# A two-layer graph network on one core: the message layer's second product with both weight parts side by side, and its first product in two PSUM banks

## The chip, the cores and the metric

The kernel runs on one core of one Trainium2 chip. The metric is the device time of one execution in microseconds (us). Between executions of one kernel the times differ by some tenths of a per cent.

## The reference, cut to what matters

There are 625 nodes with 256 features and 20625 edges sorted by their target node. Two message layers run one after the other. The change touches only the first one:

```python
e   = relu(edge_feat @ We1 + be1) @ We2 + be2        # per edge: 256 -> 512 -> 256
msg = relu(node_feat[src] + e)
out_h = segment_sum(msg, dst)                        # 625 nodes
out = relu(((1 + eps) * node_feat + out_h) @ Wn1 + bn1) @ Wn2 + bn2
```

The second layer (a gated message from 64 edge features, again summed over the edges of a node) and the layer norms behind each layer are not touched.

## The kernel before, in words

The edges are cut into 41 blocks of 512 edges (4 tiles of 128), the last one with 2 tiles. The first layer is a software pipeline over steps: in step b, TensorE makes the first product of block b (`h_mm`), the second product of block b-1 (`z_mm`), and adds the messages of block b-2 into a window of the node sums (`scatter`). Steps 1 to 4 are written out, steps 5 to 32 are 14 rounds of a loop with two steps each, steps 33 to 42 are written out again. In steps 35 to 42 the node work of the layer's end (`n1`, `n2`, transposes, node products) is put between these pieces. There is no scheduler: each engine executes the order of the code, and semaphores tie the engines together.

Every matrix value is kept as a high part and a rest (h and l), and a product is the sum of three: high by high, high by rest, rest by high. So `h_mm` is 4 chunks m of 128 hidden features, each 6 matmuls of 512 columns; chunk m goes to `bank[m]`, that is PSUM banks 0 to 3. `z_mm` makes for each of 4 tiles 12 matmuls of 256 columns (4 slices k, three passes), two tiles to a bank, in bank 4 (pair c=0) and bank 5 (pair c=1).

What the others do in step b, in their order:

- ScalarE: `relu` of pair 1 of block b-2's messages; then for each chunk m of block b two reads of the bank, `hh` (high part, L450) and `hf` (full value, L453), and the second one reports the bank as free (`h_evac`); `relu` of pair 0 of block b-1; the high part `xh` of the edge features two blocks ahead (`hi`, L421); and a small one for the second layer (L429).
- VectorE: the rests `rf` and `low` of the messages (L951 `rest0`, L957 `low0`), the rest `hl` of each chunk (L934), the add of the gathered node rows to the second product (`m0`, L943), a one-hot mask (L899), and the add of a window into the node sums (L920).
- GpSimd: issues the gathers of block b's node rows, then computes the rest `xl` of the edge features two blocks ahead (L366, after ScalarE's `hi`), then a rest for the second layer (L373).

In ScalarE's step the relu stands ahead of the chunks:

```python
if second:
    relu(b - 2, q, 1)
...
if inside(b):
    for m in range(KH):
        h_chunk(b, q, m)
```

Of the kernel before, what the change touches and what calls it, by code (L numbers as in the profile page):

```python
# [23 lines left out]
F32 = mybir.dt.float32  # L24
# [8 lines left out]
P = 128  # L33
# [65 lines left out]
def gnn_two_layers(nc, x, xT, src, dst, dst_first, efT, eaT, We1, be1, We2, be2, Wn1, bn1, Wn2, bn2, eps,  # L99
                   W1, b1, W2, b2, Wg, bg, gamma, beta, out):  # L100
    with ExitStack() as ctx:
# [19 lines left out]
        w2_raw = sb("w2_raw", [P, KD, D])  # L121
        wp_raw = sb("wp_raw", [P, 2 * D])
        we1 = [sb(f"we1_{n}", [P, KD, HID], F32R) for n in "hl"]
        we2 = [sb(f"we2_{n}", [P, KH, D], F32R) for n in "hl"]
        w2 = [sb(f"w2_{n}", [P, KD, D], F32R) for n in "hl"]
        wp_hi = sb("wp_hi", [P, 2 * D], F32R)
        wp = sb("wp", [P, 2 * D], F32R)
# [34 lines left out]
        def upper(words):  # L162
# [34 lines left out]
        low_count = sb("low_count", [1, 1])  # L197

        low_banks = [ctx.enter_context(nc.psum_tensor(f"bank{i}", [P, 512], F32)) for i in range(2)]
        u_banks = ctx.enter_context(nc.psum_tensor("u_banks", [P, 1024], F32))  # L200
        high_banks = [ctx.enter_context(nc.psum_tensor(f"bank{i}", [P, 512], F32)) for i in range(4, 8)]
        bank = low_banks + [u_banks[:, 0:512], u_banks[:, 512:1024]] + high_banks


        s_we1, s_we2, s_w2, s_wp = two("s_we1_"), sem("s_we2"), sem("s_w2"), sem("s_wp")
# [4 lines left out]
        xb2_ready, prep, base_ps, off_ps, flag_ready = sem("xb2_ready"), sem("prep"), sem("base_ps"), sem("off_ps"), sem("flag_ready")  # L210

        L = [{n: sem(f"{n}_l{k}") for n in
              ("hi_done", "lo_done", "h_mm", "h_evac", "hl_done", "z_mm", "window_mm", "m_done", "relu_done", "rest_done", "mp2_done",
               "oh_done", "acc_done", "u_mm", "rh_done", "rl_done",
               "gate_in", "gate_done", "seeded", "summed", "all_summed")} for k in range(2)]
        e_loaded, e_stored, e_hi, e_lo = two("e_loaded"), two("e_stored"), sem("e_hi"), sem("e_lo")
# [14 lines left out]
        def all_gathered(b, half):  # L231

            return 64 * half + 16 * tiles_of(b)

        def sums_at(k, u):

# [175 lines left out]
        def _(act):  # L412
# [30 lines left out]
            def h_chunk(b, q, m):  # L443

                n = KH * b + m
                act.wait_ge(L[0]["h_mm"], n + 1)
                if at_least(b, 2):
                    act.wait_ge(L[0]["z_mm"], 2 * (b - 1))
                e = tiles_of(b) * P
                nc.scalar.activation(hh[:, q, m, 0:e], bank[m][:, 0:e], ACT.Relu, bias=be1c[:, m:m + 1])  # L450
                if m >= 2 or at_least(b, 1):
                    act.wait_ge(L[0]["hl_done"], n - 1)
                nc.scalar.activation(hf[:, m % 2, 0:e], bank[m][:, 0:e], ACT.Relu, bias=be1c[:, m:m + 1]).then_inc(L[0]["h_evac"], 1)  # L453

            def relu(b, q, c):

# [90 lines left out]
        def _(pe):  # L547
# [24 lines left out]
            def h_mm(b, q, chunks=range(KH)):  # L572

                pe.wait_ge(L[0]["hi_done"], b + 1)
                pe.wait_ge(L[0]["lo_done"], b + 1)
                e = tiles_of(b) * P
                for m in chunks:
                    if at_least(b, 1):
                        pe.wait_ge(L[0]["h_evac"], KH * (b - 1) + m + 1)
                    passes = [(k, w, v) for k in range(KD) for w, v in ((0, xh), (0, xl), (1, xh))]  # L580
                    for n, (k, w, v) in enumerate(passes):
                        mm = nc.tensor.matmul(bank[m][:, 0:e], we1[w][:, k, m * P:(m + 1) * P], v[:, q, k, 0:e],  # L582
                                              start=(n == 0), stop=(n == len(passes) - 1))
                    mm.then_inc(L[0]["h_mm"], 1)

            def z_mm(b, q):

                if not at_least(b, 1):
                    pe.wait_ge(hi_w, 3)
                    pe.wait_ge(lo_w, 3)  # L590
                pe.wait_ge(L[0]["hl_done"], KH * (b + 1))
                for c in range(pairs_of(b)):
                    if at_least(b, 1):
                        pe.wait_ge(L[0]["m_done"], 2 * (b - 1) + c + 1)
                    for t in (2 * c, 2 * c + 1):
                        passes = [(k, w, v) for k in range(KH) for v, w in ((hh, 0), (hh, 1), (hl, 0))]
                        for n, (k, w, v) in enumerate(passes):
                            mm = nc.tensor.matmul(bank[4 + c][:, (t % 2) * D:(t % 2 + 1) * D], v[:, q, k, t * P:(t + 1) * P],  # L598
                                                  we2[w][:, k, :], start=(n == 0), stop=(n == len(passes) - 1))
                    mm.then_inc(L[0]["z_mm"], 1)  # L600

            def n1(m):
# [77 lines left out]
            def layer0(gen):  # L680
                def step(b, half, q):
                    if inside(b):
                        h_mm(b, q)
                    if isinstance(b, int) and not gen:
                        nodes_behind_h(b)
                    if inside(b - 1):
                        z_mm(b - 1, 1 - q)
                    if isinstance(b, int) and not gen:
                        nodes_behind_z(b)
                    if not inside(b - 1) and gen:  # L690
                        keep_warm(WARM_DRAIN, bank[3])
                    if inside(b - 2):
                        scatter(0, b - 2, q, gen)
                run_steps(pe, step, NBLK + 1, first=1, pairs=PAIRS if gen else PAIRS - 3)
                if gen:
                    for m in range(KH):
                        n1(m)
                    for t in range(HEAD_TILES):
                        n2(t)
                    for t in range(HEAD_TILES):  # L700
                        x1_t(t)
                    for t in range(HEAD_TILES - 1):
                        node_products(t)
# [129 lines left out]
        def _(dve):  # L833
# [99 lines left out]
                    dve.wait_ge(L[0]["z_mm"], 2 * (b - 1))  # L933
                nc.vector.tensor_tensor(hl[:, q, m, 0:e], hf[:, m % 2, 0:e], hh[:, q, m, 0:e].bitcast(F32), ALU.subtract).then_inc(L[0]["hl_done"], 1)  # L934

            def m0(b, half, q, c):

                dve.wait_ge(L[0]["z_mm"], 2 * b + c + 1)
                if c == 0:
                    dve.wait_ge(gathered[0][q], all_gathered(b, half))  # L940
                    if at_least(b, 2):
                        dve.wait_ge(L[0]["summed"], b - 1)
                nc.vector.tensor_tensor(mf[:, q, 2 * c:2 * c + 2, :], bank[4 + c][:, :].rearrange("p (t d) -> p t d", t=2),  # L943
                                        xg[:, q, 2 * c:2 * c + 2, 0:D], ALU.add).then_inc(L[0]["m_done"], 1)

            def rest0(b, q, c):

# [101 lines left out]
            def layer0(gen):  # L1049
                def step(b, half, q):  # L1050
                    second = inside(b - 2) and pairs_of(b - 2) == 2
                    if second:
                        rest0(b - 2, q, 1)
                    if inside(b):
                        hl_chunk(b, q, 0)
                    if second:
                        low0(b - 2, q, 1)
                    if inside(b):
                        for m in range(1, KH):
                            hl_chunk(b, q, m)  # L1060
                    if isinstance(b, int) and not gen:
                        nodes_behind_hl(b)
                    if inside(b - 1):
                        hb = half - (q == 0)
                        if not gen:
                            one_hot(0, b - 1, 1 - q, gen)
                        m0(b - 1, hb, 1 - q, 0)
                        rest0(b - 1, 1 - q, 0)
                        if pairs_of(b - 1) == 2:
                            m0(b - 1, hb, 1 - q, 1)  # L1070
                        low0(b - 1, 1 - q, 0)
                    if inside(b - 2):
                        if gen:
                            scatter_all(0, b - 2, q)
                        else:
                            add_window(0, b - 2, q, gen)
                    if isinstance(b, int) and not gen:
                        if b == NODE_STEP - 1:
                            head_inputs(HEAD_BLOCK)
                        nodes_behind_add(b)  # L1080
                if gen:
                    link(nc.vector.memset(mv[:, :, :], 1.0))
                    link(nc.vector.memset(stats[:, :, :], 1.0))
                    nc.vector.memset(low_count[:, :], 0.0).then_inc(ln, 1)
                    nc.vector.memset(low_first[:, :], 0.0).then_inc(ln, 1)
                run_steps(dve, step, NBLK + 1, first=1, pairs=PAIRS if gen else PAIRS - 3)
                if gen:
                    head_inputs(NBLK * NWIN)
                    for m in range(KH):
                        r1(m)  # L1090
                    ln_moments(range(HEAD_TILES))
                    ln_scaled(range(HEAD_TILES), 3)
                    for t in range(HEAD_TILES):
                        x1_copied(t)
                    for t in range(HEAD_TILES - 1):
                        products_out(t)
                dve.wait_ge(L[0]["acc_done"], NBLK * (NWIN if gen else 1))
# [175 lines left out]
```

## Time and profile before

| what | us |
|---|---|
| median of 3 runs (range) | 832.01 (831.04 to 835.13) |
| the profiled execution's own time | 833.9 |
| its span, first to last instruction | 832.1 |
| first layer, first to last matmul of the second product (starts) | 26.3 to 518.5 |

One execution was profiled. Its time stands 0.2% above the median of the three runs. In the rows below a matmul's recorded duration is longer than the distance to the next matmul, since matmuls overlap in the engine; the distance between starts is what one of them costs. The granted clock is a share of TensorE's full speed.

### The profile page before, as it was taken

The numbers are of one execution on the slowest core, as the hardware profiler recorded it, in microseconds if no ns is written. First come the engines' busy times: TensorE is split into PE (matmuls) and PEld (weight loads), VectorE is DVE, ScalarE is ACT, GpSimd is POOL, SyncE is SP. The second block draws the span as 40 slices with busy tenths as digits, with TensorE's granted clock in tenths as the row PEclk, the third lists the DMA queues.
The fourth block names the chain that finished last, engine by engine and source line by source line (L and its number), as shares of the span: only waits on it lengthen the run. The fifth ranks groups of instructions, "written<-read, shape, count | busy, mean of one in ns | idle before, by whom it ended". The sixth has DMA issues, their size and how long they took to land.

```text
span 832.1 us, 19750 instructions
## 1 busy us (share of the span) xinstructions
PE 790.1 (95%) x6908; PEld 721.9 (87%) x6908; DVE 638.2 (77%) x965; ACT 461.0 (55%) x721; POOL 503.7 (61%) x417
## 2 busy tenths in 40 slices
PE   6899999999999999999999999879999999999991
PEld 5789899989998999899988898669999999899990
DVE  5398776777677767776776666349999999999995
ACT  4377665666566566656665553225555555555541
POOL 3577766676667666766674641266777766677710
PEclk9999999999999999999999999999999999999996
DMA  4884433443444344334433222176776676666621
GB/s 155 259 233 144 129 108 111 139 120 102 124 139 117 104 126 139 113 99 135 139 117 94 62 82 75 48 205 201 212 215 201 205 211 203 192 205 214 209 59 33
DMA packets 63705, 120.16 MB, mean 144 GB/s; under 512 B 9979, under 2 KB 31589, under 8 KB 63670
## 3 DMA queue, kind: packets, MB, share of 16 engines
q0 software_dynamic: 20864, 63.89, 27.1%
q1 hardware_dynamic: 42374, 55.82, 21.3%
q8 instruction: 20, 0.33, 0.2%
q14 instruction: 15, 0.12, 0.0%
q10 hardware_dynamic: 432, 0.00, 0.0%
HBM read 106.50 MB, written 13.18 MB: 144 GB/s over the span
## 4 chain that ended last, share of the span: by engine, by line
PE 85%; DMA 5%; DVE 4%; issue 3%; POOL 1%; SPq 0%; ACT 0%; DVEq 0%; ACTq 0%; POOLq 0%
PE bank L598 26%; PE bank L582 13%; PE u_banks L582 12%; PE bank L790 12%; PE bank L566 6%; PE bank L758 4%; PE u_banks L777 3%; PE bank L760 2%; PE bank L762 2%; PE u_banks L778 2%; DMA xg<-ptab,src_all 2%; POOL xg L357 1%; DMA be2b<-in_be 1%; DMA xtab<-yn 1%; DMA xg<-xtab,src_all 1%
## 5 line engine op out<-in xcount | busy, mean ns | idle before, releaser
L357 POOL DMA_INDIRECT xg<-ptab,src_all x162 | 178.7, 1103 | 81.4 <-issue 41.6
L357 POOL DMA_INDIRECT xg<-xtab,src_all x162 | 177.3, 1094 | 55.5 <-issue 39.0
L598 PE MATMUL bank<-we_h,hh 128*128 128x256 f32 x648 | 182.5, 282 | 0.3 <-DVE mf_gate L943 0.3
L598 PE MATMUL bank<-we_h,hl 128*128 128x256 f32 x648 | 181.1, 280 | 0.0
L598 PE MATMUL bank<-we_l,hh 128*128 128x256 f32 x648 | 180.7, 279 | 0.0
L366 POOL TENSOR_TENSOR xl<-raw,xh 128x1024 fp32r<-128x1024 f32 (+1 forms) x40 | 94.6, 2364 | 120.7 <-ACT xh L421 120.7
L934 DVE TENSOR_TENSOR hl<-hf,hh 128x512 fp32r<-128x512 f32 (+1 forms) x164 | 115.4, 708 | 57.6 <-ACT hf L453 57.3
L459 ACT ACTIVATE mf_gate<-mf_gate 128x512 f32<-128x512 f32 x81 | 51.2, 632 | 138.8 <-DVE mf_gate L943 138.5
L598 PEld LDWEIGHTS bank<-we_h,hh 128*128 128x128 f32 x648 | 121.3, 187 | 2.8 <-issue 1.4
L598 PEld LDWEIGHTS bank<-we_l,hh 128*128 128x128 f32 x648 | 121.8, 188 | 2.0 <-issue 0.7
L598 PEld LDWEIGHTS bank<-we_h,hl 128*128 128x128 f32 x648 | 121.6, 188 | 0.0
L957 DVE TENSOR_TENSOR low<-rf 128x512 bf16<-128x512 f32 x81 | 106.7, 1317 | 0.1
L943 DVE TENSOR_TENSOR mf_gate<-bank,xg 128x512 f32<-128x512 f32 x81 | 56.0, 691 | 55.3 <-PE bank L598 53.3
L511 ACT ACTIVATE hh<-bank 128x512 fp32r<-128x512 f32 (+1 forms) x82 | 48.7, 594 | 79.5 <-PE bank L762 79.5
L951 DVE TENSOR_TENSOR rf<-mf_gate 128x512 f32<-128x512 f32 x81 | 69.3, 856 | 28.6 <-ACT mf_gate L459 28.6
L790 PE MATMUL bank<-w_h,hh 128*128 128x256 f32 x324 | 90.1, 278 | 0.5 <-ACT bank L520 0.5
L790 PE MATMUL bank<-w_h,hl 128*128 128x256 f32 x324 | 90.0, 278 | 0.0
L790 PE MATMUL bank<-w_l,hh 128*128 128x256 f32 x324 | 90.0, 278 | 0.0
L582 PE MATMUL bank<-xh,we_h 128*128 128x512 f32 (+1 forms) x164 | 67.9, 414 | 8.6 <-issue 3.5
L450 ACT ACTIVATE hh<-bank,be1c 128x512 fp32r<-128x512 f32 (+1 forms) x82 | 56.0, 682 | 36.0 <-PE bank L582 33.5
L520 ACT ACTIVATE bank<-b2b 128x512 f32<-128x512 f32 x81 | 48.7, 602 | 39.4 <-DVE mf_gate L1158 35.2
L582 PE MATMUL bank<-xl,we_h 128*128 128x512 f32 (+1 forms) x164 | 64.3, 392 | 0.0
(146 smaller groups left out, 2052.9 us busy)
## 6 DMA issues: line engine op xcount, KB each, us to landing
raw<-in_efT SPq DMA_DIRECT2D x40, 512.0 KB, 3.9
eparts<-ex SPq DMA_DIRECT2D x80, 128.0 KB
xh<-eparts SPq DMA_DIRECT2D x40, 256.0 KB
er<-in_eaT SPq DMA_DIRECT2D x80, 64.0 KB
xg<-xtab,src_all POOLq DMA_INDIRECT x162
xg<-ptab,src_all POOLq DMA_INDIRECT x162
wn<-in_Wn SPq DMA_DIRECT2D x2, 512.0 KB
ptab<-mf_gate SPq DMA_DIRECT2D x4, 250.0 KB
```

Source lines behind the costliest of these rows:

```text
L357: nc.gpsimd.indirect_dma_start(xg[:, q, t, 0:width], None, table, bass.IndirectOffsetOnAxis(ap=src_all[:, b * TPB + t:b * TPB + t + 1].bit ...
L366: nc.gpsimd.tensor_tensor(xl[:, q, :, 0:e], raw[:, q, :, 0:e], xh[:, q, :, 0:e].bitcast(F32), ALU.subtract).then_inc(L[0]["lo_done"], 1)
L450: nc.scalar.activation(hh[:, q, m, 0:e], bank[m][:, 0:e], ACT.Relu, bias=be1c[:, m:m + 1])
L459: nc.scalar.activation(mf[:, q, tiles, :], mf[:, q, tiles, :], ACT.Relu).then_inc(L[0]["relu_done"], 1)
L566: mm = nc.tensor.matmul(sums_at(k, u)[:, f * WIN:(f + 1) * WIN], part, onehot[:, u, t, :], start=(t == 0 and n == 0), stop=(t == tiles_of( ...
L582: mm = nc.tensor.matmul(bank[m][:, 0:e], we1[w][:, k, m * P:(m + 1) * P], v[:, q, k, 0:e], start=(n == 0), stop=(n == len(passes) - 1))
L598: mm = nc.tensor.matmul(bank[4 + c][:, (t % 2) * D:(t % 2 + 1) * D], v[:, q, k, t * P:(t + 1) * P], we2[w][:, k, :], start=(n == 0), stop= ...
L790: mm = nc.tensor.matmul(bank[4 + c][:, (t % 2) * D:(t % 2 + 1) * D], lhs, rhs, start=False, stop=(n == len(passes) - 1), skip_group_check= ...
L934: nc.vector.tensor_tensor(hl[:, q, m, 0:e], hf[:, m % 2, 0:e], hh[:, q, m, 0:e].bitcast(F32), ALU.subtract).then_inc(L[0]["hl_done"], 1)
L943: nc.vector.tensor_tensor(mf[:, q, 2 * c:2 * c + 2, :], bank[4 + c][:, :].rearrange("p (t d) -> p t d", t=2), xg[:, q, 2 * c:2 * c + 2, 0: ...
L951: nc.vector.tensor_tensor(rf[:, q, tiles, :], m, upper(m), ALU.subtract).then_inc(L[0]["rest_done"], 1)
L957: nc.vector.tensor_tensor(low[:, q, tiles, :], rf[:, q, tiles, :], upper(rf[:, q, tiles, :]), ALU.subtract).then_inc(L[0]["mp2_done"], 1)
```

## The change

The two parts of We2 are stored side by side, so that `hh` meets both in one matmul of 512 columns, and `hl` meets the high part in a second one of 256 columns. A tile now fills a bank of its own, and the second product takes banks 2 to 5. The left half of a bank holds hh by high plus hl by high, the right half hh by rest. VectorE adds the two halves: `m0_begin` adds the node rows to the left half, `m0_end` adds the right half to that. From block 1 on the first product has banks 0 and 1 only, so chunk m waits until chunk m-2 has been read. The core of the diff:

```diff
-        we2 = [sb(f"we2_{n}", [P, KH, D], F32R) for n in "hl"]
+        we2_both = sb("we2_both", [P, KH, 2 * D], F32R)
+        we2 = [we2_both[:, :, n * D:(n + 1) * D] for n in range(2)]
...
+        z_banks = ctx.enter_context(nc.psum_tensor("z_banks", [P, TPB * 512], F32))
+        u_banks = z_banks[:, 0:1024]
...
+        def h_bank(b, m):
+
+            return bank[m if not at_least(b, 1) else m % 2]
+
+        def z_part(c, part):
+
+            return z_banks[:, :].rearrange("p (t n) -> p t n", t=TPB)[:, 2 * c:2 * c + 2, part * D:(part + 1) * D]
...
-                    if at_least(b, 1):
-                        pe.wait_ge(L[0]["h_evac"], KH * (b - 1) + m + 1)
+                    if isinstance(b, int) and b == 1 and m < 2:
+                        pe.wait_ge(L[0]["h_evac"], m + 1)
+                    elif at_least(b, 1):
+                        pe.wait_ge(L[0]["h_evac"], KH * b + m - 1)
...
-                        passes = [(k, w, v) for k in range(KH) for v, w in ((hh, 0), (hh, 1), (hl, 0))]
-                        for n, (k, w, v) in enumerate(passes):
-                            mm = nc.tensor.matmul(bank[4 + c][:, (t % 2) * D:(t % 2 + 1) * D], v[:, q, k, t * P:(t + 1) * P],
-                                                  we2[w][:, k, :], start=(n == 0), stop=(n == len(passes) - 1))
+                        for k in range(KH):
+                            nc.tensor.matmul(bank[2 + t][:, :], hh[:, q, k, t * P:(t + 1) * P], we2_both[:, k, :],
+                                             start=(k == 0), stop=False, skip_group_check=True)
+                            mm = nc.tensor.matmul(bank[2 + t][:, 0:D], hl[:, q, k, t * P:(t + 1) * P], we2[0][:, k, :],
+                                                  start=False, stop=(k == KH - 1), skip_group_check=True)
...
-            def m0(b, half, q, c):
+            def m0_begin(b, half, q, c):
...
-                nc.vector.tensor_tensor(mf[:, q, 2 * c:2 * c + 2, :], bank[4 + c][:, :].rearrange("p (t d) -> p t d", t=2),
-                                        xg[:, q, 2 * c:2 * c + 2, 0:D], ALU.add).then_inc(L[0]["m_done"], 1)
+                tiles = slice(2 * c, 2 * c + 2)
+                nc.vector.tensor_tensor(mf[:, q, tiles, :], z_part(c, 0), xg[:, q, tiles, 0:D], ALU.add).then_inc(L[0]["m_begun"], 1)
+
+            def m0_end(b, q, c):
+
+                dve.wait_ge(L[0]["m_begun"], 2 * b + c + 1)
+                m = mf[:, q, 2 * c:2 * c + 2, :]
+                nc.vector.tensor_tensor(m, m, z_part(c, 1), ALU.add).then_inc(L[0]["m_done"], 1)
...
+                        m0_begin(b - 1, hb, 1 - q, 0)
                         if not gen:
                             one_hot(0, b - 1, 1 - q, gen)
-                        m0(b - 1, hb, 1 - q, 0)
+                        m0_end(b - 1, 1 - q, 0)
                         rest0(b - 1, 1 - q, 0)
                         if pairs_of(b - 1) == 2:
-                            m0(b - 1, hb, 1 - q, 1)
+                            m0_begin(b - 1, hb, 1 - q, 1)
                         low0(b - 1, 1 - q, 0)
+                        if pairs_of(b - 1) == 2:
+                            m0_end(b - 1, 1 - q, 1)
```

VectorE's order, from the one-hot mask or the first add of a step's second half to the sum of the window (`acc`), before:

```order
L899 TENSOR_TENSOR onehot<-iota,dst_r 128x128
L943 TENSOR_TENSOR mf_gate<-bank4,xg 128x512
L951 TENSOR_TENSOR rf<-mf_gate 128x512
L943 TENSOR_TENSOR mf_gate<-bank5,xg 128x512
L957 TENSOR_TENSOR low<-rf 128x512
L910 TENSOR_LOAD first_i
L910 ISA x2
L920 ISA
L920 TENSOR_TENSOR acc<-acc,bank6 128x2x32
```

and now (L957 is `m0_begin`, L963 `m0_end`, L912 the one-hot mask, L976 `low0`, L970 `rest0`, L947 `hl`):

```order
L957 TENSOR_TENSOR mf_gate<-z_banks,xg 128x512
L912 TENSOR_TENSOR onehot<-iota,dst_r 128x128
L963 TENSOR_TENSOR mf_gate<-mf_gate,z_banks 128x512
L970 TENSOR_TENSOR rf<-mf_gate 128x512
L957 TENSOR_TENSOR mf_gate<-z_banks,xg 128x512
L976 TENSOR_TENSOR low<-rf 128x512
L963 TENSOR_TENSOR mf_gate<-mf_gate,z_banks 128x512
L923 TENSOR_LOAD first_i
L923 ISA x2
L933 ISA
L933 TENSOR_TENSOR acc<-acc,bank6 128x2x32
```

The add that lets pair 1's relu go (L943 on bank5 before) stood ahead of `low`; its second half L963 now stands behind `low`, and the mask moved between the first pair's two adds.

TensorE's first product of one block and the start of the second one behind it, before (first matmul of each chunk with its wait):

```order
L582 MATMUL bank0<-xh,we1_h 128x512 [waits h_evac_l0,lo_done_l0,hi_done_l0]
...
L582 MATMUL bank1<-xh,we1_h 128x512 [waits h_evac_l0]
...
L582 MATMUL u_banks<-xh,we1_h 128x512 [waits h_evac_l0]
...
L582 MATMUL u_banks<-xh,we1_h 128x512 [waits h_evac_l0]
...
L598 MATMUL bank4<-we2_h,hh 128x256 [waits m_done_l0,hl_done_l0]
L598 MATMUL bank4<-we2_l,hh 128x256
L598 MATMUL bank4<-we2_h,hl 128x256
```

and now:

```order
L594 MATMUL bank0<-xh,we1_h 128x512 [waits h_evac_l0,lo_done_l0,hi_done_l0]
...
L594 MATMUL bank1<-xh,we1_h 128x512 [waits h_evac_l0]
...
L594 MATMUL bank0<-xh,we1_h 128x512 [waits h_evac_l0]
...
L594 MATMUL bank1<-xh,we1_h 128x512 [waits h_evac_l0]
...
L609 MATMUL z_banks<-we2_both,hh 128x512 [waits m_done_l0,hl_done_l0]
L611 MATMUL z_banks<-we2_both,hl 128x256
```

The third and fourth chunk write banks 0 and 1 again instead of banks 2 and 3, and in place of three 256-column matmuls stand one of 512 and one of 256 columns.

## Rows read from the trace of the kernel before

**Rows 1.** The page: its first line.

```profile
span 832.1 us, 19750 instructions
```

**Rows 2.** Busy time by stretch: start:end, length, each engine's busy us, clock, DMA.

```profile
200.00:250.00 50.00, 49.76 (x405) 45.62 (x404) 35.50 (x50) 31.47 (x50) 31.98 (x24) 1.00 0.40 118
32.00:36.00 4.00, 1.21 (x7) 0.94 (x6) 3.86 (x2) 2.40 (x5) 3.97 (x3) 1.00 0.77 175
525.00:530.00 5.00, 5.00 (x17) 3.72 (x16) 0.94 (x3) 0.74 (x3) 0.00 (x0) 0.69 0.06 22
```

**Rows 3.** Chain that ended last, 200 to 240 us: start, length, what.

```profile
202.99 0.61 PE bank L566 x24
...
214.78 0.61 PE bank L566 x24
```

**Rows 4.** The same chain near the node work and the layer's end.

```profile
442.98 1.68 PE bank L610 x4
...
518.77 0.70 DVE mf_gate L943
```

**Rows 5.** Timeline, TensorE: start, duration, engine, line, operation, out<-in, count.

```profile
203.45 0.47 PE L582 MATMUL bank<-xh,we_h 128*128 128x512 f32 x1
203.76 0.39 PE L582 MATMUL bank<-xl,we_h 128*128 128x512 f32 x1
...
206.25 0.39 PE L582 MATMUL u_banks<-xh,we_h 128*128 128x512 f32 x1
...
208.97 0.28 PE L598 MATMUL bank<-we_h,hh 128*128 128x256 f32 x1
209.09 0.28 PE L598 MATMUL bank<-we_l,hh 128*128 128x256 f32 x1
```

**Rows 6.** Timeline, ScalarE, one step.

```profile
201.11 0.63 ACT L459 ACTIVATE mf_gate<-mf_gate 128x512 f32<-128x512 f32 x1 [2.46 <-DVE mf_gate L943]
201.65 1.04 ACT L421 ACTIVATE xh<-raw 128x1024 fp32r<-128x1024 f32 x1
...
205.17 0.69 ACT L450 ACTIVATE hh<-bank,be1c 128x512 fp32r<-128x512 f32 x1 [0.79 <-PE bank L582]
205.76 0.68 ACT L453 ACTIVATE hf<-bank,be1c 128x512 f32<-128x512 f32 x1
```

**Rows 7.** Timeline, VectorE, the same step.

```profile
200.39 0.69 DVE L943 TENSOR_TENSOR mf_gate<-bank,xg 128x512 f32<-128x512 f32 x1 [0.81 <-PE bank L598]
201.78 0.69 DVE L951 TENSOR_TENSOR rf<-mf_gate 128x512 f32<-128x512 f32 x1 [0.70 <-ACT mf_gate L459]
203.03 0.69 DVE L943 TENSOR_TENSOR mf_gate<-bank,xg 128x512 f32<-128x512 f32 x1 [0.56 <-PE bank L598]
203.64 2.08 DVE L957 TENSOR_TENSOR low<-rf 128x512 bf16<-128x512 f32 x1
205.65 0.21 DVE L920 TENSOR_TENSOR acc<-acc,bank 128x64 f32 x1
```

**Rows 8.** Timeline, GpSimd, the same step.

```profile
202.78 2.40 POOL L366 TENSOR_TENSOR xl<-raw,xh 128x1024 fp32r<-128x1024 f32 x1 [3.38 <-ACT xh L421]
```

**Rows 9.** Timeline, VectorE, where it runs behind in an early step.

```profile
49.88 0.28 DVE L899 TENSOR_TENSOR onehot<-iota,dst_r 128x128 bf16<-128x128 f32 x1
50.08 0.68 DVE L943 TENSOR_TENSOR mf_gate<-bank,xg 128x512 f32<-128x512 f32 x1
```

**Rows 10.** The chain where TensorE waits for VectorE.

```profile
531.60 0.43 DVE acc L1013
532.03 0.04 issue
```

**Rows 11.** The chain in the first steps.

```profile
40.13 0.70 DVE mf_gate L943
...
59.88 0.13 PE bank L566 x5
```

**Rows 12.** Timeline, ScalarE, a step with node work.

```profile
477.66 0.29 ACT L464 ACTIVATE sd<-mv,ln_eps 125x2 f32<-125x2 f32 x1 [1.62 <-DVE mv L999]
```

More of the change, by code:

```diff
@@ L199, in gnn_two_layers @@
         low_banks = [ctx.enter_context(nc.psum_tensor(f"bank{i}", [P, 512], F32)) for i in range(2)]
-        u_banks = ctx.enter_context(nc.psum_tensor("u_banks", [P, 1024], F32))
-        high_banks = [ctx.enter_context(nc.psum_tensor(f"bank{i}", [P, 512], F32)) for i in range(4, 8)]
-        bank = low_banks + [u_banks[:, 0:512], u_banks[:, 512:1024]] + high_banks
+        z_banks = ctx.enter_context(nc.psum_tensor("z_banks", [P, TPB * 512], F32))
+        u_banks = z_banks[:, 0:1024]
+        high_banks = [ctx.enter_context(nc.psum_tensor(f"bank{i}", [P, 512], F32)) for i in range(6, 8)]
+        bank = low_banks + [z_banks[:, t * 512:(t + 1) * 512] for t in range(TPB)] + high_banks
         s_we1, s_we2, s_w2, s_wp = two("s_we1_"), sem("s_we2"), sem("s_w2"), sem("s_wp")
@@ L212, in gnn_two_layers @@
         L = [{n: sem(f"{n}_l{k}") for n in
-              ("hi_done", "lo_done", "h_mm", "h_evac", "hl_done", "z_mm", "window_mm", "m_done", "relu_done", "rest_done", "mp2_done",
+              ("hi_done", "lo_done", "h_mm", "h_evac", "hl_done", "z_mm", "m_begun", "window_mm", "m_done", "relu_done", "rest_done", "mp2_done",
                "oh_done", "acc_done", "u_mm", "rh_done", "rl_done",
@@ L449, in h_chunk @@
                 e = tiles_of(b) * P
-                nc.scalar.activation(hh[:, q, m, 0:e], bank[m][:, 0:e], ACT.Relu, bias=be1c[:, m:m + 1])
+                nc.scalar.activation(hh[:, q, m, 0:e], h_bank(b, m)[:, 0:e], ACT.Relu, bias=be1c[:, m:m + 1])
                 if m >= 2 or at_least(b, 1):
                     act.wait_ge(L[0]["hl_done"], n - 1)
-                nc.scalar.activation(hf[:, m % 2, 0:e], bank[m][:, 0:e], ACT.Relu, bias=be1c[:, m:m + 1]).then_inc(L[0]["h_evac"], 1)
+                nc.scalar.activation(hf[:, m % 2, 0:e], h_bank(b, m)[:, 0:e], ACT.Relu, bias=be1c[:, m:m + 1]).then_inc(L[0]["h_evac"], 1)
             def relu(b, q, c):
@@ L577, in h_mm @@
                 for m in chunks:
-                    if at_least(b, 1):
-                        pe.wait_ge(L[0]["h_evac"], KH * (b - 1) + m + 1)
+                    if isinstance(b, int) and b == 1 and m < 2:
+                        pe.wait_ge(L[0]["h_evac"], m + 1)
+                    elif at_least(b, 1):
+                        pe.wait_ge(L[0]["h_evac"], KH * b + m - 1)
                     passes = [(k, w, v) for k in range(KD) for w, v in ((0, xh), (0, xl), (1, xh))]
                     for n, (k, w, v) in enumerate(passes):
-                        mm = nc.tensor.matmul(bank[m][:, 0:e], we1[w][:, k, m * P:(m + 1) * P], v[:, q, k, 0:e],
+                        mm = nc.tensor.matmul(h_bank(b, m)[:, 0:e], we1[w][:, k, m * P:(m + 1) * P], v[:, q, k, 0:e],
                                               start=(n == 0), stop=(n == len(passes) - 1))
@@ L690, in step @@
                     if not inside(b - 1) and gen:
-                        keep_warm(WARM_DRAIN, bank[3])
+                        keep_warm(WARM_DRAIN)
                     if inside(b - 2):
```

## The prediction, as it was put on record

> **What bounds the kernel now.** I read the page first: the span is 832.1 us, and the profiled execution's time 833.9, so 1.8 us lie around it [rows 1]. The windows say whose time it is: TensorE is busy 49.76 of 50 us in the first layer, at granted clock 1.00, VectorE 35.5 and ScalarE 31.5 [rows 2]. The chain of waits says the same: in its steady part it never leaves TensorE, step after step of first product, second product and scatter [rows 3]. So a wait put on TensorE costs its full length, and a wait on the others only if it comes round to TensorE.
>
> I write T for the moment at which VectorE takes pair 1 of a second product: 203.03 in the step that I read, 0.20 behind the end of its issue [rows 5, 7]. A step written out takes 214.78 - 202.99 = 11.79 us. Over 32 steps, from the end of z of block 2 to that of block 34, it is (442.98 - 59.88) / 32 = 11.97, since a round of the loop costs a little more and node work begins (1.68 of it) [rows 3, 4, 11].
>
> **What TensorE saves.** A 512-column matmul costs (206.25 - 203.76) / 11 = 0.226 us, a 256-column one 209.09 - 208.97 = 0.118 (two decimals; 0.1176 over a whole product) [rows 5]. The second product was 48 x 0.1176 = 5.65 us a step, and is now 16 x 0.2265 + 16 x 0.1176 = 5.51: 0.14 saved, 5.6 over 40.5 blocks. The columns are the same; only the fixed part of 16 matmuls goes. How a 512 matmul paces among 256s is not shown; if each cost the 0.31 that one costs behind short matmuls (203.45 to 203.76), it would be 1.3 us a step worse; the first 256 behind the 512s starts at 208.97, which is 206.25 + 12 x 0.227, without an extra, so I take 0.14. The Trainium skill (TensorE: Matmul & The Clock Gate, "Wait — 56ns, not 53.3ns?") gives about 2.5 ns as the fixed cost of a matmul at full clock; by that the saving would be 16 x 2.5 = 40 ns a step, 1.6 us in all. The trace does not agree: two 256s cost 9 ns more than one 512.
>
> **What is put in the way.** Two things, and they act together.
>
> First, chunk 2 of the first product now waits for ScalarE to have read chunk 0 twice. TensorE starts h at T + 0.42 and reaches chunk 2 at 206.25 = T + 3.22 [rows 5]. ScalarE begins chunk 0 at T + 2.14, its second read 0.59 later, and that takes 0.68 [rows 6]: free at T + 3.41. With a semaphore's 0.04 [rows 10] and 0.085 for the first weights that are not loaded ahead (0.31 against 0.226 [rows 5]), this alone is 0.32 a step. It already eats the saving twice.
>
> Second, ScalarE gets to chunk 0 later, since the relu of pair 1 stands ahead of it, and that relu waits for `m0_end` of pair 1, which VectorE has behind `low0` of pair 0. I walk through it, S being the moment when pair 0 is ready, T - 2.75 (half of 5.51).
>
> - `m0_begin` at S; the mask 0.60 later (the distance between VectorE's 0.69 instructions, 203.03 to 203.64 [rows 7]); `m0_end` 0.20 behind that (49.88 to 50.08 [rows 9]), 0.69 long. It ends at S + 1.49 = T - 1.26. I give both adds the 0.69 of the add before, which also reads PSUM and SBUF. That they read over two banks is not shown; lower bound 0.69, upper bound its double.
> - relu 0.03 later (201.08 to 201.11), `hi` 0.54 behind its start, and GpSimd's `xl` 1.67 behind it (201.11 to 202.78), 2.40 long [rows 6, 8]. So `xl` runs from T + 0.44 to T + 2.84.
> - `rest0` starts 0.67 behind the relu, T - 0.56; `m0_begin` of pair 1 at T + 0.04; `low0` at T + 0.64. It comes 0.20 after `xl` has begun. Before, it came 0.86 after, and took 2.08 us: it ended 0.54 behind the end of `xl` (205.18), while the same operation takes 0.69 when GpSimd does not compute. The add at 203.03 lay under `xl` too and took its usual 0.69 [rows 7, 8]. So `low0` waits out `xl` and ends at T + 3.38.
> - `m0_end` of pair 1 starts 0.07 ahead of that (as 205.65 against 205.72 [rows 7]), T + 3.31, ends T + 4.00. Before, the one add ended at T + 0.69. This is where 3.3 us are lost.
> - relu at T + 4.03, ScalarE's first read of chunk 0 at T + 4.57, the second at T + 5.16, done T + 5.84; TensorE starts chunk 2 at T + 5.88, where it was T + 3.22. Chunk 3 finds bank 1 free (its reads end at T + 7.02, it needs it at T + 7.33).
> - Chunks 2 and 3 take 0.085 + 12 x 0.2265 = 2.80, the second product 5.51, and 0.20 later comes the next T: 5.88 + 2.80 + 5.51 + 0.20 = **14.39 us a step**, with TensorE waiting 2.66 of it. VectorE and ScalarE are done with chunk 3 at T + 10.9, ahead of the next S at T + 11.6, so nothing else joins.
>
> **Sum, against the profiled execution's 833.9:**
>
> - 32 steps from block 2's to block 34's product: 32 x 14.39 + 1.68 of node work = 462.2, before 442.98 - 59.88 = 383.1: **+79.1**.
> - The start. The first pair is added at 40.13, when the gather lands [rows 11], whatever TensorE does. From there the walk above with that offset: relu of pair 0 41.65, `xl` 43.3 to 45.7, `low0` to 46.3, `m0_end` to 46.9, chunk 0 of block 2 read by 48.7, chunk 2 at 48.8, second product of block 1 51.6 to 57.1, T at 57.3, and one step on 71.7, where it was 59.9: **+11.7**. Block 1's later chunks wait even earlier, behind ScalarE's wait for data, but the gather covers that. Some waits there are over 5 us long and bring the clock down; 525 to 530 us, behind such waits, ran at 0.69, which is 1.5 us lost [rows 2]: **+1.5**.
> - Steps 36 to 40, where node work already stands between T and h and covers part of the wait: 442.98 has 1.68 of it [rows 4], so chunk 2 was reached at T + 5.1 and waits 5.97 - 5.07 = 0.9 (twice). Step 38 has a square root on ScalarE ahead of the chunks that waits for VectorE: at 477.66 [rows 12], 1.86 behind the window sum; that sum now comes at T + 3.9, the chunks are read by T + 7.2: 2.2. Steps 39 and 40 have a half or no `xl`: 0.8 and 1.3. Less 6 x 0.14: **+5.3**.
> - The last block's add stands on the chain (518.77 [rows 4]); mask and second add: **+0.8**.
>
> 833.9 + 98.4 = 932.3; the profiled execution stands 0.2% above the median of the runs, so **930**.
>
> **Rivals.**
>
> - *`low0` slips in ahead of `xl`.* The margin is 0.20 us. Then it takes 0.69, `m0_end` ends at T + 1.94, chunk 2 starts at T + 3.82, the step is 12.33: 32 x 0.36 = 11.5, start 9, the rest 3.5, **856**. Against it: both depend on the same relu, by 1.67 and by at least 1.88, whatever TensorE does. `low0` did next to nothing for the 1.54 us that it lay under `xl`, so it matters which comes first [rows 7, 8]. The Trainium skill (SBUF — State Buffer, "Who interferes with whom") says that a VectorE instruction with two SBUF inputs and a GpSimd one that reads SBUF exclude each other, and that whichever starts first goes on to its end; by that, `xl` would wait for `low0` in this case. The trace agrees for the one order that it has, and shows no other.
> - *No stall forms: faster.* It needs chunk 0 read by T + 3.18, that is pair 1's second add started by T + 0.4 and ScalarE 0.3 quicker than its rows. Then only the saving is left: 832.0 - 5.6 + 0.8 = **827**. Against it stand the orders of three engines.
> - *The adds over two banks are dear.* At twice 0.69, three of them lie on the chain between S and the relu: up to 2 us a step, 65 in all: **980 to 995**.
> - *The clock falls in every step.* TensorE would wait 2.66 of 14.39. The trace has one such gap, 2.79 us in a stretch of 4 us at granted clock 1.00 [rows 2]. Where it fell, at half clock the 8.3 us of matmuls behind the wait would double: 32 x 8.3, about **1190**.
>
> **How the numbers follow.** The chance of the forecast is 0.76, `low0` first 0.10, no stall 0.05, dear adds 0.05, clock 0.04. The likeliest's own range is 905 to 960: 0.35 us a step for what reading rows at 0.01 and the unread operations leave, 11 us, the start 5, and the dear adds at half. To leave out no more than 2 in 10 the range must reach the first rival: 850 to 960. About 0.5% is what a measurement of this kernel tells from no change; faster 0.05, the same 0.01, slower 0.94.
>
> **What the profile would show.** A step of 14.4 us between two adds of the same pair in 100 to 400 us; the windows with TensorE near 82% busy at clock 1.00; the chain going from the second product over VectorE's first add, `low`, second add, ScalarE's relu, hh, hf, to the first product, once a step; `low` starting 0.2 behind `xl` and ending 0.54 behind it, 2.7 us long; 3.3 us between the starts of pair 1's two adds; second products of 5.51 us. A `low` of 0.69 would refute the mechanism, and a TensorE busy over 95% the whole forecast.

## The result, and the profile after

The changed kernel takes 967.5 us (median of four executions; three lie between 964.7 and 967.7), the kernel before 831.5 in the same comparison: slower by 136 us, and the ratio is 1.162 (95% interval 1.159 to 1.165). The fourth execution took 1557 us at a granted clock of 1.00; the ratio leaves it out, it was not profiled, and no run explains it. The forecast was 930, with a range up to 960: the sign and the chain of waits came as forecast, the size did not.

The page of the profiled execution (967.35 us): span, TensorE's busy time, and the granted clock in 40 slices.

```profile
span 965.5 us, 18493 instructions
...
PE 830.8 (86%) x6260; PEld 708.4 (73%) x6260; DVE 697.9 (72%) x1046; ACT 453.3 (47%) x721; POOL 497.1 (51%) x417
...
PEclk9789999999999999999999999999999999999996
```

TensorE is busy 86% of the span. The clock row shows 7 and 8 in the start, 6 at the very end and 9 between them, and a 9 stands for anything from 0.90 up. The windows tell what that digit hides: the steady part as a whole, then chunks 2 and 3 of the first product in four steps that follow one another (columns as in [rows 2], here with TensorE's weight loads, VectorE, ScalarE and GpSimd, then clock, DMA share, GB/s).

```profile
100.00:400.00 300.00, 254.50 (x1588) 207.34 (x1587) 198.14 (x273) 142.97 (x233) 148.06 (x116) 0.95 0.31 92
```

```profile
219.00:222.00 3.00, 3.00 (x14) 2.45 (x14) 1.98 (x4) 2.29 (x5) 2.39 (x3) 1.00 0.84 261
233.50:237.50 4.00, 4.00 (x11) 3.13 (x12) 2.27 (x4) 2.30 (x4) 2.77 (x3) 0.58 0.79 250
249.50:252.50 3.00, 3.00 (x13) 2.51 (x14) 1.91 (x4) 2.37 (x4) 2.39 (x3) 1.00 0.89 271
264.00:268.00 4.00, 3.89 (x11) 3.05 (x12) 2.13 (x4) 2.48 (x5) 2.95 (x3) 0.61 0.85 258
```

Where before had 1.00 [rows 2], this has 0.95 on the mean, and it is not spread: from 170 us on every second step runs these chunks at 0.58 to 0.61 on the mean, that is for most of the time at half clock, 1.2 instead of 2.4 GHz. Ahead of 170 us it is less regular (two steps in a row fall at 50 and 66 us, two in a row do not at 143 and 157). The chain of waits has the same two kinds of step:

```profile
213.00 0.69 DVE mf_gate L957
...
216.25 0.69 DVE mf_gate L963
...
218.06 0.69 ACT hf L463
218.79 3.04 PE bank L594 x12
...
227.63 0.68 DVE mf_gate L957
...
230.89 0.69 DVE mf_gate L963
...
232.80 0.59 ACT hf L463
233.43 4.61 PE bank L594 x12
```

Before, this chain was TensorE alone [rows 3]. Now it leaves TensorE in every step: first add of pair 1 (L957), a stretch named "issue" in which `low` runs, second add (L963), relu and the reads of chunk 0 (L463 is `hf`), and back to TensorE, whose 12 matmuls of chunks 2 and 3 take 3.04 us in one step and 4.61 in the next. The distance between second adds is 230.89 - 216.25 = 14.64 us and then 16.06. T is again 0.20 us behind the end of the second product's issue: 213.00 in the one step (its last matmul ends its issue at 212.80) and 227.45 in the other, where the add at 227.63 is 0.18 late, since VectorE was still busy with pair 0. The engines in the step of T = 213.00, VectorE first:

```profile
213.00 0.69 DVE L957 TENSOR_TENSOR mf_gate<-z_banks,xg 128x512 f32<-128x512 f32 x1
213.60 2.72 DVE L976 TENSOR_TENSOR low<-rf 128x512 bf16<-128x512 f32 x1
216.25 0.68 DVE L963 TENSOR_TENSOR mf_gate<-mf_gate,z_banks 128x512 f32<-128x512 f32 x1
```

```profile
216.96 0.63 ACT L469 ACTIVATE mf_gate<-mf_gate 128x512 f32<-128x512 f32 x1 [3.35 <-DVE mf_gate L963]
217.49 0.67 ACT L460 ACTIVATE hh<-bank,be1c 128x512 fp32r<-128x512 f32 x1
218.06 0.68 ACT L463 ACTIVATE hf<-bank,be1c 128x512 f32<-128x512 f32 x1
```

```profile
213.38 2.40 POOL L376 TENSOR_TENSOR xl<-raw,xh 128x1024 fp32r<-128x1024 f32 x1 [7.17 <-ACT xh L431]
```

They answer to [rows 6 to 8]. `low` starts 0.22 us behind `xl` and ends 0.54 behind its end (216.32 against 215.78), 2.72 us long instead of 2.08; the second add starts at T + 3.25; chunk 0 has been read at T + 5.74. On TensorE the first matmul of chunk 2, and further on the matmuls of a step of the second kind and the start of its second product:

```profile
218.79 0.50 PE L594 MATMUL bank<-xh,we_h 128*128 128x512 f32 x1 [2.05 <-ACT hf L463]
```

```profile
233.43 0.50 PE L594 MATMUL bank<-xh,we_h 128*128 128x512 f32 x1 [2.57 <-ACT hf L463]
...
235.16 0.63 PE L594 MATMUL bank<-xh,we_l 128*128 128x512 f32 x1
235.59 0.63 PE L594 MATMUL bank<-xh,we_h 128*128 128x512 f32 x1
...
237.88 0.40 PE L609 MATMUL z_banks<-we_both,hh 128*128 128x512 f32 x1
...
238.23 0.40 PE L609 MATMUL z_banks<-we_both,hh 128*128 128x512 f32 x1
```

Chunk 2 starts at T + 5.79 after a wait of 2.05 us in the one, and after 2.57 in the other (T + 5.98), where the loop's own overhead does not fill 0.3 us of it. Then a 512-column matmul takes 0.43 us (235.16 to 235.59) instead of 0.23. A pair of the second product, 512 and 256 columns, takes 238.23 - 237.88 = 0.35.

Yet the longer wait is not what picks the steps. In two earlier ones it is the other way round (the first matmul of chunk 2, then the windows over chunks 2 and 3):

```profile
126.83 0.50 PE L594 MATMUL bank<-xh,we_h 128*128 128x512 f32 x1 [2.01 <-ACT hf L463]
143.03 0.50 PE L594 MATMUL bank<-xh,we_h 128*128 128x512 f32 x1 [2.54 <-ACT hf L463]
```

```profile
128.00:132.00 4.00, 4.00 (x14) 3.21 (x13) 1.49 (x3) 2.15 (x4) 1.97 (x2) 0.57 0.65 200
143.00:147.00 4.00, 3.97 (x19) 3.34 (x20) 2.59 (x4) 3.31 (x6) 2.87 (x3) 1.00 0.79 251
```

### The profile page after: what moved, and what is told of

It reads as the page before. It is cut to its first block, busy times and chain, and to the rows that moved or that the text cites. A ratio compares the mean times of both kernels' runs of the same rounds, so it can differ in the third digit from the quotient of the medians.

```text
span 965.5 us, 18493 instructions
## 1 busy us (share of the span) xinstructions
PE 830.8 (86%) x6260; PEld 708.4 (73%) x6260; DVE 697.9 (72%) x1046; ACT 453.3 (47%) x721; POOL 497.1 (51%) x417
## 4 chain that ended last, share of the span: by engine, by line
PE 55%; issue 13%; DVE 13%; ACT 6%; DMA 5%; DVEq 3%; POOL 2%; ACTq 1%; SPq 0%; POOLq 0%
PE bank L594 15%; PE z_banks L609 11%; PE z_banks L803 9%; PE z_banks L611 6%; DVE mf_gate L963 4%; DVE mf_gate L957 3%; PE bank L771 3%; ACT hf L463 3%; PE bank L576 2%; POOL xg L367 2%; PE z_banks L790 2%; DVEq L923 2%; DMA xg<-ptab,src_all 2%; ACT mf_gate L469 2%; ACT hh L460 2%
## 5 line engine op out<-in xcount | busy, mean ns | idle before, releaser
L594 PE MATMUL bank<-xh,we_h 128*128 128x512 f32 (+1 forms) x324 | 146.3, 452 | 101.7 <-ACT hf L463 95.2
L609 PE MATMUL z_banks<-we_both,hh 128*128 128x512 f32 x648 | 231.9, 399 | 0.0
L947 DVE TENSOR_TENSOR hl<-hf,hh 128x512 fp32r<-128x512 f32 (+1 forms) x164 | 115.1, 704 | 124.5 <-ACT hf L463 124.5
L611 PE MATMUL z_banks<-we_both,hl 128*128 128x256 f32 x648 | 182.5, 282 | 0.0
L609 PEld LDWEIGHTS z_banks<-we_both,hh 128*128 128x128 f32 x648 | 123.6, 191 | 29.6 <-issue 0.7
L594 PE MATMUL bank<-xh,we_l 128*128 128x512 f32 (+1 forms) x324 | 137.7, 425 | 0.0
L976 DVE TENSOR_TENSOR low<-rf 128x512 bf16<-128x512 f32 x81 | 131.0, 1617 | 0.1
L611 PEld LDWEIGHTS z_banks<-we_both,hl 128*128 128x128 f32 x648 | 122.7, 189 | 2.5 <-issue 0.7
L463 ACT ACTIVATE hf<-bank,be1c 128x512 f32<-128x512 f32 (+1 forms) x162 | 109.9, 678 | 0.0
L803 PE MATMUL z_banks<-w_h,hh 128*128 128x256 f32 x324 | 90.2, 278 | 0.5 <-ACT z_banks L530 0.5
L970 DVE TENSOR_TENSOR rf<-mf_gate 128x512 f32<-128x512 f32 x81 | 56.0, 691 | 47.4 <-ACT mf_gate L469 47.4
L803 PE MATMUL z_banks<-w_h,hl 128*128 128x256 f32 x324 | 90.0, 278 | 0.0
L803 PE MATMUL z_banks<-w_l,hh 128*128 128x256 f32 x324 | 90.0, 278 | 0.0
L957 DVE TENSOR_TENSOR mf_gate<-z_banks,xg 128x512 f32<-128x512 f32 x81 | 55.9, 690 | 43.4 <-PE z_banks L611 41.6
```

Source lines behind the costliest of these rows:

```text
L463: nc.scalar.activation(hf[:, m % 2, 0:e], h_bank(b, m)[:, 0:e], ACT.Relu, bias=be1c[:, m:m + 1]).then_inc(L[0]["h_evac"], 1)
L594: mm = nc.tensor.matmul(h_bank(b, m)[:, 0:e], we1[w][:, k, m * P:(m + 1) * P], v[:, q, k, 0:e], start=(n == 0), stop=(n == len(passes) - 1))
L609: nc.tensor.matmul(bank[2 + t][:, :], hh[:, q, k, t * P:(t + 1) * P], we2_both[:, k, :], start=(k == 0), stop=False, skip_group_check=True)
L611: mm = nc.tensor.matmul(bank[2 + t][:, 0:D], hl[:, q, k, t * P:(t + 1) * P], we2[0][:, k, :], start=False, stop=(k == KH - 1), skip_group_ ...
L957: nc.vector.tensor_tensor(mf[:, q, tiles, :], z_part(c, 0), xg[:, q, tiles, 0:D], ALU.add).then_inc(L[0]["m_begun"], 1)
L976: nc.vector.tensor_tensor(low[:, q, tiles, :], rf[:, q, tiles, :], upper(rf[:, q, tiles, :]), ALU.subtract).then_inc(L[0]["mp2_done"], 1)
```

## The experiments

**e1: the second add ahead of `low`.** Only VectorE's order changes.

```diff
                             m0_begin(b - 1, hb, 1 - q, 1)
+                            m0_end(b - 1, 1 - q, 1)
                         low0(b - 1, 1 - q, 0)
-                        if pairs_of(b - 1) == 2:
-                            m0_end(b - 1, 1 - q, 1)
```

> The changed kernel with one edit: pair 1's second add stands directly behind its first one, ahead of the rest's rest (low) of pair 0. My theory (the step is set by pair 1's second add, which waits behind low, which waits behind GpSimd's xl): the relu of pair 1 is let go 2 us earlier, chunk 0 of the first product is read as soon as it is made, chunk 2 waits only 0.3 us, the granted clock stays at 1.00 in the steady part, a step takes 12.0 to 12.4 us instead of 14.6 and 16.1, and the time is about 853 us (845 to 865). Rival (two banks for the first product are too few by themselves, whatever the order of the adds): steps stay over 14 us and the time over 930 us.

Measured: 860.1 us, ratio to before 1.032 (1.029 to 1.035). Four fifths of the loss are gone by moving one instruction. VectorE, and ScalarE's first read of chunk 0:

```profile
215.55 0.68 DVE L957 TENSOR_TENSOR mf_gate<-z_banks,xg 128x512 f32<-128x512 f32 x1
216.27 0.69 DVE L963 TENSOR_TENSOR mf_gate<-mf_gate,z_banks 128x512 f32<-128x512 f32 x1
216.88 2.02 DVE L976 TENSOR_TENSOR low<-rf 128x512 bf16<-128x512 f32 x1
```

```profile
216.99 0.63 ACT L469 ACTIVATE mf_gate<-mf_gate 128x512 f32<-128x512 f32 x1 [0.83 <-DVE mf_gate L963]
217.54 0.69 ACT L460 ACTIVATE hh<-bank,be1c 128x512 fp32r<-128x512 f32 x1
```

`low` is still held (2.02 us), but nothing waits for it. The steps take 12.0 and 12.6 us, the clock from 100 to 400 us is 1.00. The rival, two banks too few in any order, is out at this size.

**e2: two banks alone,** in the kernel before.

```diff
-                        pe.wait_ge(L[0]["h_evac"], KH * (b - 1) + m + 1)
...
+                        pe.wait_ge(L[0]["h_evac"], KH * b + m - 1)
...
-                        mm = nc.tensor.matmul(bank[m][:, 0:e], ...
+                        mm = nc.tensor.matmul(h_bank(b, m)[:, 0:e], ...
```

> The kernel before with one edit: the first product's chunks alternate between banks 0 and 1 from block 1 on. The narrow second product and its single add stay. My theory: 0.32 us of wait a step (the second read of chunk 0 ends 3.41 us behind T, TensorE would be there at 3.22) and 10 us at the start, where ScalarE stands behind the first gather: 832 + 13 + 10, about 855 us, clock 1.00 in the steady part. Rival (two banks cost nothing by themselves, all of the loss is in the split add): 832 to 836 us. Rival (two banks alone are the whole loss): over 930 us.

Measured: 853.3 us, 1.025 (1.021 to 1.028). Steps of 12.17 and 12.47 us, clock 1.00 in the steady part: the two banks cost 0.38 us a step by themselves (395.2 us from block 2's product to block 34's, where before took 383.1) and 7 us in the start, and are about a sixth of the whole loss. The median of e1, which has the wide product and both adds as well, stands 6.8 us above it.

**e3: work in the wait.** Idle matmuls of 128 columns into bank 7.

```diff
                 for m in chunks:
+                    if m == 2 and at_least(b, 2) and not (isinstance(b, int) and b >= NODE_STEP):
+                        keep_warm(WARM_WAIT)          # 11
```

> The changed kernel with 11 idle 128-column matmuls of ones into the unused bank 7, between chunk 1 and chunk 2 of the first product in steps 2 to 34, where TensorE waits 2.0 to 2.6 us. Nothing of the kernel's own work is changed. My theory for the miss of the forecast (in every second step the wait brings TensorE to half clock, and chunks 2 and 3 take 4.6 us instead of 3.0): the fall no longer comes, all steps take 14.4 to 14.7 us, the time goes down by 20 to 28 us to about 942 us. Rival (the long steps are long for another reason, and the clock in them is only a sign): both kinds of step stay, 965 us or more, since the matmuls add work.

Measured: 937.3 us, 1.125 (1.122 to 1.129). The steady part, and the idle matmuls (11 of them are 22 instructions, 2.6 us):

```profile
100.00:400.00 300.00, 297.59 (x2110) 257.34 (x2109) 209.04 (x289) 151.95 (x248) 158.79 (x124) 1.00 0.34 98
```

```profile
221.45 2.62 PE L724 MATMUL bank<-ones_f 128*128 128x128 f32 x22
224.19 0.50 PE L597 MATMUL bank<-xh,we_h 128*128 128x512 f32 x1
```

TensorE gets more work and the kernel becomes 30 us faster. All steps take 14.43 or 14.73 us between second adds. Both kinds of step wait for the same thing as in the changed kernel; only the clock is different. So the clock was the cause of the long steps and not a sign of them. To the last block's second product the gain is 25.8 us, 3.3 at the start and 22.6 in the steady steps; the rest of the 30 lies behind it, a part that took 311 to 318 us in the profiled executions of all these kernels, whatever was changed.

**e4: half of `xl`.**

```diff
-                nc.gpsimd.tensor_tensor(xl[:, q, :, 0:e], raw[:, q, :, 0:e], xh[:, q, :, 0:e].bitcast(F32),
+                ks = slice(0, 1) if b >= 2 else slice(0, KD)
+                nc.gpsimd.tensor_tensor(xl[:, q, ks, 0:e], raw[:, q, ks, 0:e], xh[:, q, ks, 0:e].bitcast(F32),
```

> The changed kernel, but GpSimd computes xl (the rest of the edge features) only for the first half of the features from block 2 on, so the second half's rests are those of blocks 0 and 1. xl then takes 1.2 us instead of 2.4. My theory (low waits out the whole of xl because both read from SBUF): low takes 1.5 us instead of 2.7, the step loses 1.2 us, and with a wait of 1.4 us or less the clock does not fall: 13.2 to 13.5 us a step, about 895 us. Rival (low is slowed by something else, or the chain does not go through it): low keeps 2.7 us, or the time stays within 955 to 968 us.

Measured: 897.4 us, 1.076 (1.074 to 1.079). GpSimd's work and `low`:

```profile
217.43 1.29 POOL L377 TENSOR_TENSOR xl<-raw,xh 128x512 fp32r<-128x512 f32 x1 [5.57 <-ACT xh L432]
```

```profile
217.65 1.61 DVE L977 TENSOR_TENSOR low<-rf 128x512 bf16<-128x512 f32 x1
219.19 0.68 DVE L964 TENSOR_TENSOR mf_gate<-mf_gate,z_banks 128x512 f32<-128x512 f32 x1
```

`xl` lost 1.1 us, `low` lost 1.1, and the step came to 13.32 and 13.51 us at clock 1.00. TensorE still waits 1.0 to 1.5 us in each step. Against e3, which also has clock 1.00, the 32 steps are 37.1 us shorter (430.7 against 467.8), 1.16 a step: what `low` lost comes back whole. This is the link between GpSimd and the chain.

**e5: three banks,** on top of e1.

```diff
...
-            return bank[m if not at_least(b, 1) else m % 2]
+            if not at_least(b, 1):
+                return bank[m]
+            if isinstance(b, int) and b >= LOOP_END:
+                return bank[m % 2]
+            return bank[(0, 1, 7, 0)[m]]
...
```

> The changed kernel with pair 1's second add ahead of low, and with three banks for the first product until step 32: chunks 0 to 3 go to banks 0, 1, 7 and 0 (bank 7 is unused there), from step 33 on to banks 0 and 1 as in the changed kernel. The wide second product and the split adds stay. My theory (with the add ahead, the only thing left is the wait of chunk 2 on the reads of chunk 0): no wait of TensorE in the steady part, steps of 11.7 and 12.05 us, so the saving of the wide product shows as 0.05 to 0.1 us a step; the start still loses about 6 us and the steps from 33 on about 6, together about 843 us. Rival (wide matmuls in between narrow ones, or the second add, cost TensorE more than the narrow product did): steps longer than before's 11.79 and 12.10, over 850 us.

Measured: 842.6 us, 1.014 (1.011 to 1.018). Scatters in its chain, two steps apart:

```profile
208.09 0.61 PE bank L589 x24
...
231.89 0.61 PE bank L589 x24
```

231.89 - 208.09 = 23.80 us for two steps, and the same two steps of before took 23.92 (202.99 to 226.91 in its chain). The wait is gone, and what the wide product itself is worth can be read: 0.06 us a step. The second product takes 5.58 us instead of 5.65. What keeps the kernel behind is the start (5.7 us) and the blocks behind block 34 (4.4 us).

**e6: three in the wait.** As e3 with 3 idle matmuls.

```diff
-WARM_WAIT = 11
+WARM_WAIT = 3
```

> As e3, but only 3 of the idle matmuls, which TensorE issues at once, so that a wait of about 2 us stays in every step of 2 to 34. In the changed kernel steps with 2.05 us of wait kept the clock and steps with 2.57 us lost it. If the length of the wait decides: all steps at 14.4 to 14.7 us, about 940 us as with 11 of them. If it is the share of work that TensorE does in a step: half clock in a good part of the steps still, 950 to 967 us.

Measured: 960.0 us, 1.155 (1.151 to 1.158). First matmuls of chunk 2 in two steps that follow one another, and the chain's pieces that begin with them:

```profile
213.36 0.50 PE L597 MATMUL bank<-xh,we_h 128*128 128x512 f32 x1 [1.40 <-ACT hf L464]
...
227.98 0.50 PE L597 MATMUL bank<-xh,we_h 128*128 128x512 f32 x1 [1.91 <-ACT hf L464]
```

```profile
213.36 3.02 PE bank L597 x12
...
227.98 4.61 PE bank L597 x12
```

The clock fell in every second step, as without them, and here behind a wait of 1.91 us, while the changed kernel kept it behind 2.05 and even 2.54. Steps 2 to 7 of this run waited 1.3 to 2.4 us and kept the clock (14.4 to 14.6 us each). So the length of the wait alone doesn't decide. The time lies in the range expected for the second alternative, 950 to 967 us, but no run shows that alternative to be the reason. What picks the steps stays open.

**e7 and e8: the late add with four banks,** in the kernel before. e7 puts pair 1's add behind `low`; e8 does too, and lets VectorE wait for the end of the second product ahead of `low`.

```diff
...
-                        if pairs_of(b - 1) == 2:
-                            m0(b - 1, hb, 1 - q, 1)
+                        dve.wait_ge(L[0]["z_mm"], 2 * (b - 1) + pairs_of(b - 1))     # e8 alone
                         low0(b - 1, 1 - q, 0)
+                        if pairs_of(b - 1) == 2:
+                            m0(b - 1, hb, 1 - q, 1)
```

> The kernel before (narrow product, one add a pair, four banks for the first product) with one edit: pair 1's add stands behind low of pair 0, as its second half does in the changed kernel. My theory (the late relu costs time only because two banks tie TensorE to ScalarE's first read): ScalarE starts the chunks 2.4 us later, with four banks TensorE does not notice, 831 to 836 us. Rival (the late add is dear by itself): over 850 us.

> e7 did not make the relu late: with nothing between rest and low, low started before xl and took 0.69 us. Here VectorE waits for the end of the second product before low, so low starts behind xl and is held, and pair 1's add comes behind it, in the kernel before with its four banks. My theory (a late relu costs only where two banks tie TensorE to the first read): pair 1's add starts 2.6 us behind T, ScalarE's first read of a chunk moves by 1.8 us, TensorE has no wait in the steady part, 831 to 837 us. Rival (the late relu is dear with any number of banks): over 850 us.

Measured: e7 833.5 us, 1.0005 (0.998 to 1.003); e8 833.5 us, 1.001 (0.999 to 1.003). e7 did not do what it was for, and showed something else. `low` and `xl` in it:

```profile
202.34 0.69 DVE L957 TENSOR_TENSOR low<-rf 128x512 bf16<-128x512 f32 x1
```

```profile
202.62 2.67 POOL L366 TENSOR_TENSOR xl<-raw,xh 128x1024 fp32r<-128x1024 f32 x1 [3.38 <-ACT xh L421]
```

With nothing between `rf` and `low`, `low` comes 0.28 us ahead of `xl`, takes its 0.69, and it is `xl` that is longer, 2.67 us instead of 2.40. So pair 1's add was not late in e7, and only e8 tests that. In e8 the order is the other one (VectorE, then ScalarE's first read, then the chain):

```profile
214.67 2.92 DVE L957 TENSOR_TENSOR low<-rf 128x512 bf16<-128x512 f32 x1 [0.31 <-PE bank L598]
217.51 0.68 DVE L943 TENSOR_TENSOR mf_gate<-bank,xg 128x512 f32<-128x512 f32 x1
```

```profile
218.76 0.67 ACT L450 ACTIVATE hh<-bank,be1c 128x512 fp32r<-128x512 f32 x1
```

```profile
202.84 0.61 PE bank L566 x24
...
214.63 0.61 PE bank L566 x24
...
226.77 0.61 PE bank L566 x24
```

`low` is held for 2.92 us, the add comes 2.8 us late, ScalarE reads its first chunk 1.6 us after TensorE has made it, and the steps are before's, 11.79 and 12.14 us. With four banks TensorE had room for all of it.

**e9: the start and the end of e5.**

```diff
...
+            if isinstance(b, int) and b <= 2:
+                return bank[(0, 1, 7, 6)[m]]
...
                         h_chunk(b, q, m)
+                        if m == 1 and isinstance(b, int) and b in (NODE_STEP + 3, NODE_STEP + 4):
+                            root(...)                 # was ahead of chunk 0
```

> e5 with its two leftover losses taken away: in steps 1 and 2 chunk 3 goes to bank 6, which the scatter needs only later, so all four chunks have a bank; three banks until step 34 instead of 32; and in steps 38 and 39 ScalarE takes the square root behind chunk 1 instead of ahead of chunk 0. My theory: the start gives back 5.5 us and the end 3, so 842.6 goes to about 834 us, with steps of 11.75 and 12.05 us as in e5. Rival (the split adds make the start and the end longer, not the banks): 840 us or more.

Measured: 839.4 us, 1.009 (1.006 to 1.011). 3 us came back where 8.5 were expected: the start still loses 3.5 us and the blocks behind block 34 lose 2.4. The start's chain now goes through VectorE's and ScalarE's work on two blocks instead of TensorE. How much of the rest is due to the split adds was not taken apart. No version of the wide product beat the kernel before.

## Why the prediction missed, by its own steps

**What held.** The walk from T to chunk 2 came to a tenth: second add T + 3.25 (forecast 3.31), relu + 3.96 (4.03), first read + 4.49 (4.57), chunk 2 + 5.79 (5.88); in the other kind of step chunk 2 came at + 5.98. e1 and e4 show two of its links, e8 that it needs the two banks to cost anything. The rival in which `low` comes first did not happen here; e7 shows the other order in the kernel before, and only 0.2 to 0.3 us lie between the two. The rivals of a faster kernel and of dear adds are out: both adds took 0.68 to 0.69 us over two banks.

**The step that failed** is the rival "the clock falls in every step" and the row that I set against it. I took one gap of 2.79 us at clock 1.00 [rows 2] for proof that a wait of 2.66 is harmless, gave the fall 0.04, and priced it only as all or nothing: 8.3 us in every step, 1190. It came in every second step of the steady part and lasted no longer than chunks 2 and 3, so that it cost 4.61 - 3.04, about 1.6 us, each time. e3 measures it in its place: 25.8 us to the end of the first layer. That is most of the miss of 35 us; with it as a term the forecast would have been 956.

Other rows speak against reading that one so. In e7 and e8 the same gap of the start is 3.01 and 3.16 us long, and the clock from 35 to 39 us is 0.59; in e9 it is 3.08, with 1.00. So behind such a gap the clock may fall or stay. And already the row of before with clock 0.69 (525 to 530 us) does not lie behind waits of over 5 us, as the prediction has it, but behind two of 0.9:

```profile
522.07 0.18 PE L566 MATMUL bank<-onehot,mf_gate 128*128 128x32 bf16 x1 [0.91 <-DVE acc L920]
523.44 1.16 PE L737 MATMUL bank<-hT,wn 128*128 128x125 f32 x8 [0.93 <-DVE hT L970]
```

**The terms, against what they measured** (spans; the whole is 133.4 us, forecast 98.4):

| term | forecast | measured | how read |
|---|---|---|---|
| 32 steps | +79.1 | +107.3 | second product of block 2 to that of block 34, 490.4 us |
| of this at clock 1.00 | 79.1 | about 85 | e3: 467.8 us for the same steps |
| start | +11.7 and 1.5 | +16.0 | T of block 2's product 75.9, forecast 71.7 and the 1.5 |
| end | +5.3 and 0.8 | +8.5 | block 34's product to the last one, 84.3 us; before 75.8 |
| behind it | 0 | +1.5 | within the 311 to 318 us of all runs |

Some smaller terms were sized too low. Chunks 2 and 3 take 2.88 us in TensorE's own starts (218.79 to the second product at 221.67), not 2.80; the chain's 3.04 counts the last matmul in full. The second product takes 5.58, not 5.51: a 512-column matmul between 256s costs 0.23, so the saving is 0.07 us a step and not 0.14, and e5 confirms 0.06. By the rule of the Trainium skill that I weighed (TensorE: Matmul & The Clock Gate, "Wait — 56ns, not 53.3ns?") it would be 0.04, an estimate; the measurement lies between the two. The walk also had no term for the loop: in e3 the steps written out take 14.43 us from one chunk 2 to the next, those of the loop 14.55 and 14.62. In the start the gather landed at 41.1 us instead of 40.1, and both steps had the clock down, where I gave one 1.5 us. In the end step 38 is 4.1 us longer than before, where I had 2.2 of wait less the saving: the clock fell there too, and its chunks 2 and 3 took 4.59 us in the chain instead of 3.04.

## What to carry to other kernels

Banks are slack: four banks hid 2.8 us of lateness on another engine (e8), two hid none, and the wide product bought with them was worth 0.06 us a step. Before an add or a copy is split, follow what its second half lets go, and put that half ahead of work that nobody waits for. A wait that returns in every step has to be priced with the clock too, also in between "never" and "always".

## What the runs showed of the hardware

- Behind waits of TensorE of 1.9 to 2.6 us, once in 14 to 16 us, the granted clock fell to half for a few us in about every second step (the changed kernel, e6); behind others of 1.9 to 2.54 us it did not. Behind waits up to 1.5 us it never fell in the steady part of e4. Filling the wait with idle matmuls removed the fall (e3).
- A VectorE and a GpSimd instruction that both read two operands from SBUF held each other up, and the first went on to its end: behind `xl`, `low` takes 2.7 us (1.6 when `xl` is halved, e4); ahead of it, 0.69, and `xl` takes 2.67 instead of 2.40 (e7). This is what the Trainium skill says (SBUF — State Buffer, "Who interferes with whom"), and the trace agrees now for both orders.
- Reading two halves of two banks in one VectorE instruction cost no more than reading one bank: 0.68 to 0.69 us for 512 columns.
